# A feed-forward stage with its second product one tile further behind, and VectorE's four operations per tile in another order

**Profile.** One profiled execution on the slowest core, in us unless ns is written; L12 is line 12 of the kernel. 1 busy time (PEld: TensorE's weight loads), 2 busy tenths in 40 slices (PEclk: granted clock), 3 DMA queues, 4 the chain that ended last, 5 costly groups with the idle time before them and its releaser, 6 DMA issues.

```text
span 1431.5 us, 22191 instructions; the slowest of 8 cores (1422.0 to 1431.5 us)
## 1 busy us (share of the span) xinstructions
PE 1339.8 (94%) x6232; PEld 603.2 (42%) x6232; DVE 1073.8 (75%) x1664; ACT 813.2 (57%) x1303; POOL 602.7 (42%) x435
## 2 busy tenths in 40 slices
PE   5896998999999977799999999999999999999998
PEld 2342444444444423344444444444444444444443
DVE  5426884553326789998888889889889889888883
ACT  5531552451216756666766766666676765766660
POOL 0814253441646566534443433433443443443430
PEclk9998999999999999999999999999999999999999
DMA  8677696669998851321031021022023013002102
GB/s 271 187 230 238 159 265 205 220 231 203 335 297 288 293 171 45 74 79 33 16 82 52 15 75 60 16 60 74 16 38 95 2 38 95 16 26 64 30 16 96
DMA packets 124540, 171.93 MB, mean 120 GB/s; under 512 B 74620, under 2 KB 74620, under 8 KB 124420
## 3 DMA queue, kind: packets, MB, share of 16 engines
q1 hardware_dynamic: 124420, 170.52, 39.8%
HBM read 103.38 MB, written 50.33 MB: 107 GB/s over the span
## 4 chain that ended last, share of the span: by engine, by line
PE 58%; DVE 19%; issue 13%; DMA 4%; ACT 4%; SPq 1%; DVEq 1%; POOL 0%; ACTq 0%; POOLq 0%
PE pf L643 16%; PE pf L671 9%; PE pf L656 8%; PE pf L531 8%; DVE gb L947 6%; DVE rbits L939 4%; PE pf L452 3%; PE pf L424 3%; DVE rbits L950 3%; PE pf L480 3%; PE pf L395 2%; DVE ub L964 2%; DMA ring<-xs 2%; PE pf L520 1%; DVE bn L722 1%
## 5 line engine op out<-in xcount | busy, mean ns | idle before, releaser
L1246 POOL TENSOR_TENSOR gb<-gb,ga 128x512 f32<-128x512 f32 x256 | 363.7, 1421 | 515.1 <-ACT gb L1102 515.1
L656 PE MATMUL pf<-w,yt 128*128 128x512 bf16 x1024 | 261.2, 384 | 26.5 <-ACT yt L1110 25.0
L1110 ACT ACTIVATE yt<-rbits 128x512 bf16<-128x512 int32 x256 | 160.8, 628 | 213.4 <-DVE rbits L950 213.3
L950 DVE SCALAR_TENSOR_TENSOR rbits<-ga,gb 128x512 int32<-128x512 f32 x256 | 260.2, 1017 | 27.5 <-DVE gb L947 0.9
L643 PE MATMUL pf<-z2cmA,w 128*128 128x512 bf16 x1024 | 244.0, 383 | 16.7 <-ACT kb L1094 16.7
L671 PE MATMUL pf<-w,yt 128*128 128x512 bf16 x1024 | 251.9, 380 | 0.0
L643 PE MATMUL pf<-z2cmB,w 128*128 128x512 bf16 x1024 | 241.9, 379 | 0.0
L1094 ACT ACTIVATE kb<-pf,b1x 128x512 int32<-128x512 f32 x256 | 173.5, 678 | 89.7 <-PE pf L643 88.3
L947 DVE SCALAR_TENSOR_TENSOR gb<-rbits,gb 128x512 f32<-128x512 int32 x256 | 202.4, 791 | 3.3 <-POOL gb L1246 3.2
L939 DVE TENSOR_SCALAR rbits<-kb 128x512 int32<-128x512 int32 x256 | 148.8, 581 | 44.9 <-ACT kb L1094 44.6
L1102 ACT ACTIVATE gb<-kb,c 128x512 f32<-128x512 int32 x256 | 181.0, 707 | 0.0
(11 more groups left out here) (93 smaller groups left out, 1108.0 us busy)
## 6 DMA issues: line engine op xcount, KB each, us to landing
ring<-xs SPq DMA_DIRECT2D x64, 512.0 KB, 5.7
ring<-w_h SPq DMA_DIRECT2D x64, 512.0 KB, 8.0
x1scr<-xo SPq DMA_DIRECT2D x32, 512.0 KB, 3.3
xh<-x1scr SPq DMA_DIRECT2D x64, 256.0 KB, 3.3
ys<-xh SPq DMA_DIRECT2D x64, 256.0 KB, 2.2
zscr<-Z SPq DMA_DIRECT2D x32, 256.0 KB, 5.4
z2scr<-z2b SPq DMA_DIRECT2D x32, 256.0 KB, 2.6
ring<-wq_h SPq DMA_DIRECT2D x8, 512.0 KB, 5.1
```

Of the source, the lines that this page charges most:

```text
L656: mm = t.matmul(bank(tt), y_tile(c, ft, tt), w2[:, ft, 0:512], start=(ft == 0), stop=(ft == 31))
L950: v.scalar_tensor_tensor(out=rbits[n % 4][:], in0=ga[n % 2][:], scalar=256.0, in1=gb[n % 2][:], op0=ALU.mult, op1=ALU.add).then_inc(S["v_h ...
L1110: a.activation(out=yt[:, r, q, :, :] if c % 2 == 0 else yt[:, r, :, q, :], in_=rbits[n % 4][:].rearrange("p (a b) -> p a b", a=4), func=AF ...
L1246: g_.tensor_tensor(out=gb[n % 2][:], in0=gb[n % 2][:], in1=ga[n % 2][:], op=ALU.subtract).then_inc(S["g_d"], 1)
```

**Old kernel.**

| what | before |
|---|---|
| time, median of 3 runs (lowest to highest) | 1439.39 us (1436.79 to 1488.41) |
| the profiled execution, its time | 1433.04 us |
| its span, slowest core (all cores) | 1431.5 us (1422.0 to 1431.5) |
| PE busy | 1339.8 us, 94% |
| DVE busy | 1073.8 us, 75% |
| ACT busy | 813.2 us, 57% |
| POOL busy | 602.7 us, 42% |
| granted TensorE clock, mean of the core | 0.984 |

**Task.**

```python
def float2fix(x, mantissa_bits):
    s = jnp.float32(2.0 ** mantissa_bits)
    q = jnp.round(x * s) / s
    return x + jax.lax.stop_gradient(q - x)

def pwlin_gelu_basic(x, mantissa_bits_in, mantissa_bits_out):
    # _PWL_X: 33 points from -4 to 4, _PWL_Y: the exact GELU there
    xq = float2fix(x, mantissa_bits_in)
    y = jnp.interp(xq, _PWL_X, _PWL_Y)
    y = jnp.where(xq > 4.0, xq, jnp.where(xq < -4.0, jnp.float32(0.0), y))
    return float2fix(y, mantissa_bits_out)

h = jnp.einsum('bsd,df->bsf', x, w1) + b1      # 1024 -> 4096
h = float2fix(h, MANT_BITS)                    # MANT_BITS = 8
h = pwlin_gelu_basic(h, MANT_BITS, MANT_BITS)
h = float2fix(h, MANT_BITS)
out = jnp.einsum('bsf,fd->bsd', h, w2) + b2    # 4096 -> 1024
return float2fix(out, MANT_BITS)
```

**Change tried.**

`LAG` goes from 4 to 5. In chunk 0 the two tiles at a time come at steps 24 to 26 and not 24 to 27. In later chunks `first_half` takes two tiles at a time at steps 10 to 14 and not 10 to 15. After the last step the halves are issued in another order: the first four groups of row tiles 0 and 1 alternate with the five remaining tiles of `first_half`. On VectorE the two bit operations of tile `n` and the two arithmetic operations of tile `n-2` were in the order low bits, high bits, multiply, add; they are now low bits, multiply, high bits, add. One `out_half` moves from step 12 to step 16, and number 55 from behind the loop to the step of the last tile.

```diff
--- before.py
+++ after.py
@@ -20,7 +20,7 @@
 D = 1024
 FF = 4096
 NF = 32
-LAG = 4
+LAG = 5
 SCALE = float(np.float32(1.0) / np.float32(np.sqrt(np.float32(2048.0))))
 EPS = 1e-5
 
@@ -678,32 +678,33 @@
                 t.wait_ge(d_z2cm[c % 2], 128 * (c // 2 + 1))
                 for ft in range(32):
                     ffn1(c, ft)
-                    if ft < LAG:
-                        if c >= 1:
-                            second_half(c - 1, 0, ft)
-                            first_half(c - 1, 32 - LAG + ft)
-                    elif c == 0:
-                        if 24 <= ft < 28:
+                    if c == 0:
+                        if 24 <= ft < 27:
                             first_half(0, 2 * ft - 32)
                             first_half(0, 2 * ft - 31)
                         elif ft >= 8:
                             first_half(0, ft - 8 if ft < 24 else ft - LAG)
+                    elif ft < LAG:
+                        second_half(c - 1, 0, ft)
+                        first_half(c - 1, 32 - LAG + ft)
                     elif ft < 10:
                         for grp in (2 * ft - LAG, 2 * ft - LAG + 1):
                             second_half(c - 1, grp // 8, grp % 8)
-                    elif ft < 16:
+                    elif ft < 15:
                         first_half(c, 2 * ft - 20)
                         first_half(c, 2 * ft - 19)
                     else:
                         second_half(c - 1, ft // 8, ft % 8)
                         first_half(c, ft - LAG)
-            for r in range(4):
-                second_half(7, 0, r)
-            for ft in range(32 - LAG, 32):
-                first_half(7, ft)
-            for r in range(4, 8):
-                second_half(7, 0, r)
-            for tt in range(1, 4):
+            for tt in range(2):
+                for r in range(4):
+                    second_half(7, tt, r)
+                for ft in ((27, 28), (29, 30, 31))[tt]:
+                    first_half(7, ft)
+            for tt in range(2):
+                for r in range(4, 8):
+                    second_half(7, tt, r)
+            for tt in range(2, 4):
                 for r in range(8):
                     second_half(7, tt, r)
 
@@ -930,7 +931,7 @@
             v.tensor_scalar(out=b1x[:], in0=b1c, scalar1=256.0, scalar2=None, op0=ALU.mult).then_inc(S["v_set"], 1)
             out_stage(1)
 
-            def split_bits(n):
+            def low_bits(n):
                 v.wait_ge(S["a_k"], n + 1)
                 if n >= 4:
                     v.wait_ge(S["a_i"], n - 3)
@@ -938,14 +939,18 @@
                     v.wait_ge(d_z2st[n - 2], 256)
                 v.tensor_scalar(out=rbits[n % 4][:], in0=kb[n % 3][:], scalar1=63, scalar2=None,
                                 op0=ALU.bitwise_and).then_inc(S["v_bits"], 1)
+
+            def high_bits(n):
                 v.wait_ge(S["v_bits"], n + 1)
                 v.tensor_scalar(out=kb[n % 3][:], in0=kb[n % 3][:], scalar1=-64, scalar2=None,
                                 op0=ALU.bitwise_and).then_inc(S["v_ar"], 1)
 
-            def interpolate(n):
+            def weigh(n):
                 v.wait_ge(S["g_d"], n + 1)
                 v.scalar_tensor_tensor(out=gb[n % 2][:], in0=rbits[n % 4][:], scalar=4.0, in1=gb[n % 2][:],
                                        op0=ALU.mult, op1=ALU.mult).then_inc(S["v_mul"], 1)
+
+            def interpolate(n):
                 v.wait_ge(S["v_mul"], n + 1)
                 v.scalar_tensor_tensor(out=rbits[n % 4][:], in0=ga[n % 2][:], scalar=256.0, in1=gb[n % 2][:],
                                        op0=ALU.mult, op1=ALU.add).then_inc(S["v_h"], 1)
@@ -954,6 +959,8 @@
                 c, h, tt = n // 8, (n % 8) // 4, n % 4
                 if h == 0:
                     v.wait_ge(S["pe_o"], 4 * c + tt + 1)
+                elif c == 7 and tt < 2:
+                    v.wait_ge(S["pe_y"], 32 * c + 12 + 4 * tt)
                 else:
                     v.wait_ge(S["pe_y"], 32 * c + 8 * (tt + 1))
                 if n == 0:
@@ -968,10 +975,14 @@
                 v.scalar_tensor_tensor(out=xh[n % 6][:], in0=ub[n % 2][:], scalar=float(2.0 ** -8),
                                        in1=xh[n % 6][:], op0=ALU.mult, op1=ALU.add).then_inc(S["v_o"], 1)
 
-            out_steps = {4: 0, 5: 1, 7: 2, 8: 3, 10: 4, 12: 5, 24: 6}
+            out_steps = {4: 0, 5: 1, 7: 2, 8: 3, 10: 4, 16: 5, 24: 6}
             for n in range(258):
                 if n < 256:
-                    split_bits(n)
+                    low_bits(n)
+                if n >= 2:
+                    weigh(n - 2)
+                if n < 256:
+                    high_bits(n)
                 if n >= 2:
                     interpolate(n - 2)
                 c, ft = n // 32, n % 32
@@ -980,7 +991,9 @@
                         out_half(8 * (c - 2) + 7)
                     elif c >= 1 and ft in out_steps:
                         out_half(8 * (c - 1) + out_steps[ft])
-            for n in range(55, 64):
+                    elif n == 255:
+                        out_half(55)
+            for n in range(56, 64):
                 out_half(n)
```

**Predicted.** From chunk 1 on TensorE was taken to set the time, in chunk 0 the chain of VectorE, ScalarE and GpSimd. The terms 12 + 4 - 1 + 5 = 20 us off 1439 gave 1419 us, between 1407 and 1431.

**After the run.** The edit saved 1.5% of the run time.

The changed kernel takes 1416.05 us (median of 4 runs, 1414.42 to 1420.32) beside 1439.97 us of the kernel before. The ratio is 0.9845, with a 95% interval from 0.9826 to 0.9864: 22.3 us off 1439.97. This ratio, like all that follow, leaves out executions in the slower state that the chip's cores are sometimes in, such as the 1488.41 us at the top of the range before.

What follows compares the result with a forecast made beforehand.

Steps and rivals of the forecast that it cites:

- The seven waits: Chunks 1 to 7: TensorE's waits for a `yt` tile nearly all go, as it is asked for 1.7 us later; 12 us.
- In later chunks this gives only slack.: Chunks after 0: VectorE's two saved gaps, 0.4 us a tile, give only slack, as TensorE sets the time.
- At the end I count 4 us: End of kernel: 16 matmuls of row tile 1 fill TensorE's 2.23 us wait; 4 us with the slower matmuls that follow.
- the one more `first_half`: Moves from chunk 0, where TensorE idles, to the full part; costs about 0.9 us, counted as 1 against the gain.
- In chunk 0, 13 us at most, I take 5: Chunk 0: two VectorE gaps less save 0.4 us a tile over 32 tiles; 5 us taken as GpSimd's blocking remains.
- The strongest way to the other side: Multiply delays high bits; if ScalarE waits for those, chunk 0 grows 22 us and later chunks lose slack: 1447 us.

**Why the prediction was right in its time and wrong in its main reason.**

**The total.** Forecast was 1419 us, between 1407 and 1431; measured were 1416.05 us, a ratio of 0.9845 (0.9826 to 0.9864), within 2%, which the forecast held likeliest. The stages came to 11.9 us in chunks 1 to 7, 3.5 at the end and 6.2 in chunk 0, beside the forecast's 12, 3 (4 less 1) and 5. That the largest term came out is luck: its cause was wrong, and VectorE's order, changed in the same step, did the work.

**What moved the time.** VectorE's new order per tile: low bits, multiply, high bits, add, the arithmetic being that of the tile two behind, so that no operation follows the one that it needs. With it alone the kernel took 1413.07 us beside 1434.98 of the kernel before, a ratio of 0.9849 (0.9832 to 0.9865), as much as the whole change. With TensorE's new order and the five tiles of distance alone it took 1425.61 us, a ratio of 0.9941.

**The seven waits.** The prediction said that TensorE asks for a tile too early once in each of chunks 1 to 7, and that its new order asks about 1.7 us later, so that nearly all of these waits goes, 12 us. Chunks 1 to 7 fell from 786.7 to 774.8 us, 11.9 us, so the size was right. The step that failed is the cause. With TensorE's order alone these chunks took 786.3 us: the waits for `yt` turned into 11.5 us of waits for PSUM banks that VectorE had to read. With VectorE's order alone they took 772.1 us. The wait row named the tile that came late, and I read it as a question of when TensorE asks. I never asked why it was late. From the start of its `ffn1` a tile took 13.6 us to be ready where nothing was in the way, and 18.1 us at tile 11 of 0 to 31, after six `out_half`s (bias, rounding, residual) in nine steps; TensorE asks at 16.4 us. The 1.7 us were misread besides: tile 11 is asked for a whole step later after the change, 19.9 us from its start, and not half a step.

**"In later chunks this gives only slack."** This said that VectorE's new order, which saves 0.4 us per tile in gaps, had no effect where TensorE sets the time, and it was the dearest sentence of the prediction. Slack was just what was missing there. VectorE was busy 88% of the time from 720 to 1370 us and 68% after. With the old order it fell behind at the `out_half`s, because GpSimd's subtraction, 1.27 us alone, holds up an operation of VectorE that starts after it: high bits of 0.42 us took 1.48, an add of 0.69 us took 1.57. Two runs show that it is the sum of gaps and blocking that counts, over the nine steps with the six `out_half`s: with GpSimd's subtraction cut to an eighth of its columns and the old order, gaps and all, VectorE took 31.6 us for them and not 35.2, and chunks 1 to 7 took 771.6 us; with only one of the two dependent pairs parted, operations of VectorE on average as long as before, it took 33.9 us, and chunks 1 to 7 took 772.6. Half of the cure gives all of the gain, since only the 1.7 us by which tile 11 missed its time had to be made up.

**"At the end I count 4 us", for the wait of 2.23 us for the last tiles and the slower matmuls behind it.** The size was right. The end fell from 41.8 to 38.3 us, 3.5 us, though it holds four matmuls more, 0.86 us: the one more `first_half`, which the prediction took off in the full chunks, lands here. The slower matmuls were worth nearly as much as the wait. Before, the granted clock was 0.66 on average from 1400 to 1405 us, so at the lower of its two levels for part of that time; four matmuls took 1.86 us and not 1.02, and the 112 that follow 25.19 us and not 24.34. But 2.6 us of the gain came with VectorE's order alone (39.15 us): a wait of 1.56 us stayed, but the clock behind it stayed at 1.00. TensorE's order alone left 0.10 us of wait and took 38.6 us with the four more matmuls. Putting TensorE's old end back in the changed kernel cost 0.8 us there. So either part brings most of it, each in its way; I gave it to one.

**"In chunk 0, 13 us at most, I take 5", for the gaps that VectorE saves there.** Chunk 0 fell from 116.1 to 109.9 us. VectorE's order alone gave 3.7 us of this (112.4), TensorE's alone 4.0 (112.1), in which the `first_half` that leaves chunk 0 (0.86 us) is contained. So the 6.2 us hold gains of both parts, and the size of the term was right in part by chance. GpSimd's blocking does remain: the low bits still take 1.25 us beside a cast.

**The strongest way to the other side,** that the high bits behind the multiply would hold up ScalarE, did not occur. In the full chunks ScalarE waited 140.1 us for VectorE's add before and 0.4 us after. Even in the changed kernel with the multiply put ahead of the low bits, where VectorE waits 193.2 us for GpSimd between 720 and 1360 us, the ratio was 0.9842.

**What the other parts are worth.** Beside VectorE's order, the rest of the change, with the distance of five tiles, gives 2.5 us in chunk 0 and 0.9 us at the end and takes 2.7 us in chunks 1 to 7. These 2.7 lie in a wait of 2.1 to 2.2 us for a PSUM bank in chunk 1 of every core, and in the granted clock behind it: on four cores, whose chunks 1 to 7 took 775.6 us or more where the others took 774.0 or less, it fell (0.66 on average from 640 to 645 us on the slowest, where eight matmuls took 3.36 us and not 1.89). The ratios with and without it, 0.9845 and 0.9849, can't be told apart. How much the moved `out_half` does by itself wasn't tried.

**What to carry to other kernels.**

When a busy engine waits for one tile per round, measure how late each tile of the round is before moving the request: if the lateness grows through the round, the supplier has no slack, and asking later only finds its next overdue result. An engine with four short operations per tile, some of which need the one before, can be helped by interleaving two tiles, so that no operation stands next to the one that it needs; here it paid because a neighbour engine could block it besides. And a sum that comes out right proves none of its terms; one run for each half of a change showed here that a single part carried it all, and that the gains of the two (21.7 us for VectorE's order, 8.5 for TensorE's) don't add.

**What the runs showed of the hardware that was not expected.**

GpSimd's operation can be the blocked one as well. With VectorE's order low bits, multiply, add, high bits, where the add follows the multiply that it needs, both engines start in the same instant, VectorE's multiply takes its usual 0.68 us and GpSimd's subtraction 1.81 us and not 1.27; then the add, started 0.79 us into it, takes 1.57 us:

```profile
969.40 1.81 POOL L1253 TENSOR_TENSOR gb<-gb,ga 128x512 f32<-128x512 f32 x1 [3.40 <-ACT gb L1109]
969.40 0.68 DVE L949 SCALAR_TENSOR_TENSOR gb<-rbits,gb 128x512 f32<-128x512 int32 x1
...
970.19 1.57 DVE L954 SCALAR_TENSOR_TENSOR rbits<-ga,gb 128x512 int32<-128x512 f32 x1
```

The operation of `out_half` that reads PSUM isn't held up. In the kernel before, started 0.12 us behind a subtraction, it takes 0.68 us, while the one behind it, with two operands in SBUF, takes 0.91 us and not 0.69:

```profile
972.61 1.34 POOL L1246 TENSOR_TENSOR gb<-gb,ga 128x512 f32<-128x512 f32 x1 [3.40 <-ACT gb L1102]
972.73 0.68 DVE L964 TENSOR_TENSOR ub<-pf,b2b 128x512 int32<-128x512 f32 x1
...
973.59 0.91 DVE L968 SCALAR_TENSOR_TENSOR xh<-ub,xh 128x512 f32<-128x512 int32 x1 [0.17 <-DVE ub L964]
```

The Trainium skill, page "SBUF — State Buffer", section "Who interferes with whom", says the same: an operation of VectorE with at most one input in SBUF, outside its two-port modes, doesn't contend with GpSimd, and one with two such inputs does with an instruction of GpSimd that reads SBUF.

TensorE's clock need not fall after a wait of this length. In the kernel before it fell behind the wait of 2.23 us at the end, and behind the one of 2.22 us in chunk 1 it fell on two of the eight cores only; on the slowest the four matmuls took 1.02 us. After the change the wait of 2.1 to 2.2 us in chunk 1 was followed by the lower clock on four of the eight cores. Behind 1.56 us (VectorE's order alone) and 1.79 us (one dependent pair parted) at the end the four matmuls took 1.02 us. What decides it, these runs don't show.
